# Iterative pseudo-inverse: first products written to the opposite half of the partitions, interleaved with second products of another sample

### Which function is being tuned?

```python
def moore_penrose_iter_pinv(x, iters=6):
    abs_x = jnp.abs(x)
    z = jnp.swapaxes(x, -1, -2) / (jnp.max(abs_x.sum(-1)) * jnp.max(abs_x.sum(-2)))
    I = jnp.eye(x.shape[-1], dtype=x.dtype)
    for _ in range(iters):
        xz = x @ z
        z = 0.25 * z @ (13.0 * I - xz @ (15.0 * I - xz @ (7.0 * I - xz)))
    return z
...
attn2_inv = moore_penrose_iter_pinv(attn2, 6)
out = attn1 @ (attn2_inv @ (attn3 @ v))
```

### What was edited?

- The first product of a head reads its half of the partitions and writes the other half of the PSUM bank (`across`). The scaled copy C crosses over too: two ScalarE instructions of half the partitions each, instead of one, and in the last step all 64 columns instead of the last 16.
- VectorE forms G from C instead of W, on the half where C and B now lie; the next W is formed there as well. So a head changes sides at every step and is back after six.
- The order of issue goes from batches of four samples to slots of one sample: in slot j TensorE issues the first products of sample-step j alternately with the second products of sample-step j - 2, and then at most two tail pieces. VectorE does the end of step j - 2, then G of j, then its tail pieces; ScalarE does the copy of j, then its tail pieces.
- The scale `SC` moves out of the last step's constants into a column of `zr`.

```diff
...
@@ -1591,14 +1593,24 @@
         clear(nc, [S["red"], Z["setup"], Z["dve_chain"]])
 
         TOTAL = GROUPS * STEPS
+        LAG = 2
+        assert SL == 2 * LAG
+        across = [(sides[0][1], sides[1][1]), (sides[1][1], sides[0][1])]
 
 
         def tail(t, back):
             r, s = divmod(t - back, STEPS)
             return SL * (r - 1) + s if 1 <= r <= GROUPS and s < SL else None
 
-        BACK = {"heads": 0, "divide": 0, "o_turn": 1, "project": 2, "add": 2, "norm": 3, "y_turn": 4, "logits": 5, "store": 5}
-        END = TOTAL + STEPS + 3
+        AT = {"project": (0, 2), "heads": (1, 0), "o_turn": (2, 1), "y_turn": (2, 4), "logits": (3, 5),
+              "add": (0, 2), "divide": (1, 0), "norm": (2, 3), "store": (3, 5)}
+
+        def tails(j, use):
+            t, i = divmod(j, SL)
+            return tail(t, AT[use][1]) if AT[use][0] == i else None
+
+        SLOTS = TOTAL * SL
+        END = (TOTAL + STEPS + 3) * SL
 
         with nc.Block() as block:
             @block.sync
@@ -1643,32 +1655,38 @@
                     link(dve.tensor_tensor(row, row, tb[n % SL][0:N, 0:D], ALU.add))
                     norm_stats(dve, link, row, yst[n % SL], ymv[n % SL], N, Z["var"])
 
-                for t in range(END):
+                def step_end(x):
+                    t, s = divmod(x, SL)
                     r, k = divmod(t, STEPS)
-                    if r < GROUPS:
-                        for s in range(SL):
-                            dve.wait_ge(Z["a_ps"], SL * t + s + 1)
-                            dve.scalar_tensor_tensor(gg[s][:], w[r % 2][s][:], LINEAR, tiles(b[s]), ALU.mult, ALU.add)\
-                               .then_inc(Z["g"], 1)
-                    for use, what in (("norm", norm), ("store", store), ("divide", divide), ("add", add)):
-                        n = tail(t, BACK[use])
+                    dve.wait_ge(Z["n_ps"], x + 1)
+                    if k < STEPS - 1:
+                        dve.scalar_tensor_tensor(w[r % 2][s][:], tiles(b[s]), QUARTIC, cc[s][:], ALU.mult, ALU.add)\
+                           .then_inc(Z["wn"], 1)
+                    else:
+                        if r:
+                            dve.wait_ge(Z["o_ps"], SL * (r - 1) + s + 1)
+                        for i, rows in sides:
+                            last = dve.scalar_tensor_tensor(
+                                zr[s][rows, :, HD * i:HD * i + HD], tiles(b[s])[rows, :, LR:LM],
+                                QUARTIC, cc[s][rows, :, LR:LM], ALU.mult, ALU.add)
+                        last.then_inc(Z["zr"], 1)
+
+                def cubed(x):
+                    s = x % SL
+                    dve.wait_ge(Z["c"], x + 1)
+                    dve.wait_ge(Z["a_ps"], x + 1)
+                    dve.scalar_tensor_tensor(gg[s][:], cc[s][:], LINEAR / 3.25, tiles(b[s]), ALU.mult, ALU.add)\
+                       .then_inc(Z["g"], 1)
+
+                for j in range(END):
+                    if LAG <= j < SLOTS + LAG:
+                        step_end(j - LAG)
+                    if j < SLOTS:
+                        cubed(j)
+                    for use, what in (("add", add), ("divide", divide), ("norm", norm), ("store", store)):
+                        n = tails(j, use)
                         if n is not None:
                             what(n)
-                    if r < GROUPS:
-                        for s in range(SL):
-                            dve.wait_ge(Z["n_ps"], SL * t + s + 1)
-                            dve.wait_ge(Z["c"], SL * t + s + 1)
-                            if k < STEPS - 1:
-                                dve.scalar_tensor_tensor(w[r % 2][s][:], tiles(b[s]), QUARTIC, cc[s][:], ALU.mult, ALU.add)\
-                                   .then_inc(Z["wn"], 1)
-                            else:
-                                if r:
-                                    dve.wait_ge(Z["o_ps"], SL * (r - 1) + s + 1)
-                                for i, rows in sides:
-                                    last = dve.scalar_tensor_tensor(
-                                        zr[s][rows, :, HD * i:HD * i + HD], tiles(b[s])[rows, :, LR:LM],
-                                        QUARTIC / SC, cc[s][rows, :, LR:LM], ALU.mult, ALU.add)
-                                last.then_inc(Z["zr"], 1)
                 dve.wait_ge(Z["lg"], B)
 
             @block.scalar
@@ -1677,43 +1695,47 @@
                     act.wait_ge(w_in[r % 2][s], 16 * (r // 2 + 1))
                     act.mul(w[r % 2][s][:], wr[r % 2][s][:, :, 0:LM], cinv[:]).then_inc(Z["w"], 1)
 
+                def other_side(x):
+                    t, s = divmod(x, SL)
+                    r, k = divmod(t, STEPS)
+                    if k:
+                        act.wait_ge(Z["wn"], SL * ((STEPS - 1) * r + k - 1) + s + 1)
+                    else:
+                        act.wait_ge(Z["w"], SL * r + s + 1)
+                        if r:
+                            act.wait_ge(Z["zr"], SL * (r - 1) + s + 1)
+                    for here, there in across:
+                        last = act.mul(cc[s][there, :, :], w[r % 2][s][here, :, :], 3.25)
+                    last.then_inc(Z["c"], 1)
+
                 for s in range(SL):
                     scaled(0, s)
-                for t in range(END):
+                for j in range(END):
+                    t, s = divmod(j, SL)
                     r, k = divmod(t, STEPS)
-                    if r < GROUPS:
-                        for s in range(SL):
-                            ws = w[r % 2][s]
-                            if k:
-                                act.wait_ge(Z["wn"], SL * ((STEPS - 1) * r + k - 1) + s + 1)
-                            else:
-                                act.wait_ge(Z["w"], SL * r + s + 1)
-                                if r:
-                                    act.wait_ge(Z["zr"], SL * (r - 1) + s + 1)
-                            if k < STEPS - 1:
-                                act.mul(cc[s][:], ws[:], 3.25).then_inc(Z["c"], 1)
-                            else:
-                                act.mul(cc[s][:, :, LR:LM], ws[:, :, LR:LM], 3.25 / SC).then_inc(Z["c"], 1)
-                    n = tail(t, BACK["o_turn"])
-                    if n is not None:
-                        act.wait_ge(Z["oT_ps"], n + 1)
-                        turned(act, tb[n % SL], oT0[n % SL], oT1[n % SL], T_AT).then_inc(Z["oT"], 1)
-                    n = tail(t, BACK["y_turn"])
-                    if n is not None:
-                        act.wait_ge(Z["yT_ps"], n + 1)
-                        turned(act, tb[n % SL], yT0[n % SL], yT1[n % SL], T_AT).then_inc(Z["yT"], 1)
+                    if j < SLOTS:
+                        other_side(j)
+                    for use, done, ready, o0, o1 in (("o_turn", "oT_ps", "oT", oT0, oT1), ("y_turn", "yT_ps", "yT", yT0, yT1)):
+                        n = tails(j, use)
+                        if n is not None:
+                            act.wait_ge(Z[done], n + 1)
+                            turned(act, tb[n % SL], o0[n % SL], o1[n % SL], T_AT).then_inc(Z[ready], 1)
                     if k == 4 and r + 1 < GROUPS:
-                        for s in range(SL):
-                            scaled(r + 1, s)
+                        scaled(r + 1, s)
 
             @block.tensor
             def _(pe):
-                def each_head(lhs, rhs, out, a, onto):
-                    for q in range(PAIRS):
-                        for _, k in sides:
-                            last = pe.matmul(out[k, q * LM + a:(q + 1) * LM], lhs[k, q, 0:LR], rhs[k, q, a:LM],
-                                             start=(q == 0 and not onto), stop=True, skip_group_check=True)
-                    return last
+                def square(x, q, here, there):
+                    t, s = divmod(x, SL)
+                    m = w[t // STEPS % 2][s]
+                    return pe.matmul(b[s][there, q * LM:(q + 1) * LM], m[here, q, 0:LR], m[here, q, :], start=(q == 0), stop=True,
+                                     skip_group_check=True)
+
+                def fourth(x, q, here):
+                    t, s = divmod(x, SL)
+                    a = 0 if t % STEPS < STEPS - 1 else LR
+                    return pe.matmul(b[s][here, q * LM + a:(q + 1) * LM], gg[s][here, q, 0:LR], gg[s][here, q, a:LM],
+                                     start=False, stop=True, skip_group_check=True)
 
                 def heads(n):
                     r, s = divmod(n, SL)
@@ -1747,27 +1769,34 @@
                     pe.matmul(o, yT0[s][:], sw0[:], start=True, stop=False)
                     pe.matmul(o, yT1[s][:], sw1[:], start=False, stop=True).then_inc(Z["lg_ps"], 1)
 
-                for t in range(END):
-                    r, k = divmod(t, STEPS)
-                    if r < GROUPS:
-                        for s in range(SL):
-                            ws = w[r % 2][s]
-                            if k:
```

(43 more changed lines are left out.)

### What did one profiled run look like?

The page is one execution under the profiler, slowest core; times in us unless marked ns, Lnnn a source line. Parts: engine busy times, 40 slices in busy tenths (PEclk is TensorE's granted clock), DMA queues, the critical chain, the costliest instruction groups (busy, mean ns, idle before and its releaser), DMA issues. The chain is left out here.

```text
span 3129.3 us, 105165 instructions
## 1 busy us (share of the span) xinstructions
PE 2756.6 (88%) x44860; PEld 2561.8 (82%) x44860; DVE 2008.3 (64%) x5033; ACT 1346.4 (43%) x3306; POOL 619.9 (20%) x1014
## 2 busy tenths in 40 slices
PE   6689999999999756995599999899999999963998
PEld 6678888888888645995599999799999999953997
DVE  7466766666666464554388888677777777741333
ACT  5245555555555302442266666433333333301443
POOL 1112121212211124552011111000000000022553
PEclk9789999999999757998699999799999999956999
DMA  7300000000000026562111111221111111014553
GB/s 228 95 1 2 2 2 2 2 2 2 2 2 2 1 71 194 175 171 87 66 65 68 68 65 71 76 76 54 37 48 50 53 40 46 15 58 162 173 172 108
DMA packets 90558, 204.34 MB, mean 65 GB/s; under 512 B 12994, under 2 KB 52780, under 8 KB 87751
## 3 DMA queue, kind: packets, MB, share of 16 engines
q1 hardware_dynamic: 79729, 177.53, 17.2%
q0 software_dynamic: 10368, 20.10, 3.0%
HBM read 147.15 MB, written 51.91 MB: 64 GB/s over the span
## 5 line engine op out<-in xcount | busy, mean ns | idle before, releaser
L1714 PE MATMUL banks<-l_w 48*48 48x64 f32 x9216 | 290.2, 222 | 14.3 <-ACT l_w L1678 14.0
L1714 PEld LDWEIGHTS banks<-l_w 48*48 48x48 f32 x9216 | 280.3, 125 | 14.7 <-ACT l_w L1678 14.2
L1714 PE MATMUL banks<-l_g 48*48 48x64 f32 (+1 forms) x9216 | 277.5, 217 | 0.0
L1714 PEld LDWEIGHTS banks<-l_g 48*48 48x48 f32 x9216 | 264.2, 124 | 7.5 <-issue 4.1
L1062 ACT ACTIVATE f_hT<-banks,f_w1s 128x128 f32<-128x128 f32 x648 | 178.9, 376 | 202.4 <-PE banks L1088 202.4
L1651 DVE SCALAR_TENSOR_TENSOR l_g<-l_w,banks 128x384 f32<-128x384 f32 x384 | 211.5, 554 | 55.9 <-PE banks L1714 20.4
L1694 ACT ACTIVATE l_c<-l_w 128x384 f32<-128x384 f32 x320 | 163.8, 523 | 178.8 <-DVE l_w L1662 133.7
L1098 PE MATMUL banks<-f_w2s,f_hT 128*128 x1296 | 239.0, 335 | 0.0
L1098 PEld LDWEIGHTS banks<-f_w2s,f_hT 128*128 128x128 f32 x1296 | 207.7, 190 | 12.8
L479 DVE TENSOR_REDUCE l_nm<-banks 93x12 f32<-93x1116 f32 x64 | 84.3, 1316 | 191.8 <-PE banks L630 191.8
L1662 DVE SCALAR_TENSOR_TENSOR l_w<-banks,l_c 128x384 f32<-128x384 f32 x320 | 173.1, 556 | 32.2 <-PE banks L1714 11.7
(11 more groups left out here) (352 smaller groups left out, 6757.8 us busy)
## 6 DMA issues: line engine op xcount, KB each, us to landing
f_w1s<-f_w SPq DMA_DIRECT2D x108, 579.0 KB, 4.0
landmark_p<-l_p1T SPq DMA_DIRECT2D x64, 279.0 KB, 2.8
l_pT<-landmark_p SPq DMA_DIRECT2D x64, 279.0 KB, 2.8
landmark_w<-l_w SPq DMA_DIRECT2D x64, 195.0 KB, 3.1
l_wr<-landmark_w SPq DMA_DIRECT2D x64, 195.0 KB, 3.8
f_w2s<-f_w SPq DMA_DIRECT2D x16, 576.0 KB, 7.6
rows<-h SPq DMA_DIRECT2D x2, 4557.0 KB
pe_xa<-img SPq DMA_DIRECT2D x8, 1024.0 KB, 6.7
```

The costliest lines, as they stand in the source:

```text
L1714: last = pe.matmul(out[k, q * LM + a:(q + 1) * LM], lhs[k, q, 0:LR], rhs[k, q, a:LM], start=(q == 0 and not onto), stop=True, skip_group_c ...
```

### What were the times without the change?

| what | value |
|---|---|
| time, median of 3 runs | 3123.64 us (3121.8 to 3126.58) |
| the profiled execution's own time | 3131.12 us |
| its span | 3129.3 us |
| TensorE matmul (PE) busy, whole span | 2756.6 us, 88% |
| VectorE (DVE) busy, whole span | 2008.3 us, 64% |
| ScalarE (ACT) busy, whole span | 1346.4 us, 43% |
| granted TensorE clock, whole span | 0.915 of full |
| first to last product of line 1714 | 2039.6 to 2735.7 us |

### What was expected?

It took TensorE to bound the stage of about 696 us: 450 us products, 128 us tails and 45 us waits make about 625 us, 70 us less, so 3053 us for the kernel, range 3005 to 3135 us.

### Faster or slower?

Run time went up by 4.9%.

The changed kernel takes 3282.47 us (median of 4 runs, 3275.72 to 3289.03) against 3124.25 us before: a ratio of 1.049, with a 95% interval of 1.0465 to 1.0523. It is 158 us slower. Nearly all of that lies in the stage of the pseudo-inverse: the second products run from 2045.3 to 2893.2 us, 848 us, where they ran for 692 us before, 156 us more.

A forecast was written before the change was run, and what follows sets the result against it.

The forecast's parts named there:

- the other 128 us are the tails, which stay: TensorE in the pseudo-inverse stage: of about 696 us, the 128 us outside the line 1714 products were to remain unchanged.
- 24.4 ns a record: TensorE's products: the weight-loading cost that remains however well streaming overlaps, from 16-column products, against about 30.8 ns a record before.
- 450 us of products: TensorE in the stage: 18,432 records at 24.4 ns, where the products took 568 us before.
- 45 us of waits: Stage: estimated waits with three engines near 500 to 580 us, a two-slot lag and tails in uneven slots.
- The overlap: TensorE's products: alternating all four array quarters instead of two overlaps streaming, giving 578 us with tails, 118 us less.
- The rival named for a slower result: Quarters sharing rows don't overlap: products stay 568 us, hand-over adds 0.1 us in 384 slots, about 3160 us; slower 0.22.
- VectorE's forms: VectorE in the stage: work unchanged, 518 us busy, so it binds nearly as hard as TensorE.
- the crossing copies: ScalarE in the stage: each half copy costs what the whole did, 402 us; the engine about 490 us.

### Why was the prediction wrong?

**The main cause.** The changed kernel is slower because TensorE ran at 1.2 GHz in nearly the whole stage of the pseudo-inverse: the granted clock there is 0.50, where the kernel before had 0.93 to 0.98 in most windows of 100 us. A sample-step takes 2.21 us on average, and 1.48 us in the only 10 us at the full clock; before it took 1.80 us. The stage begins at 0.50 in both kernels; before, the clock rose within some 5 us, and in the changed kernel it stayed there but for those 10 us. Two parts of the change keep it down, and only together do they account for all of it: the small tail products stand behind every sample instead of behind four, and all four quarters of the array work at once. With the four quarters alone undone the kernel took 3290 to 3396 us, with the tails alone put back behind four samples 3216 us, with both undone 3080 us, and only in the last did the clock stay up (windows at 1.00 through most of the stage). Why four quarters keep the clock down is not shown; that the array is done before its next operands are ready is a possible reason, no more.

**The step that failed: the clock was taken as given.** The forecast took "the other 128 us are the tails, which stay", and 24.4 ns a record, from a trace at a clock of 0.93, and so took for granted that a TensorE with less to do keeps the clock of a TensorE that was 100% busy. In its sum the stage was 450 us of products, 128 us of tails and 45 us of waits, about 625 us. It took 848 us: 384 x 1.28 = 491 us of products and 357 us of everything else, tails and waits together, where 173 us were forecast. The heads of one sample went from 1.18 to 2.09 us. A hint stood in the profile of before: in seven of the eight slices in which TensorE is 3 to 6 tenths busy the clock reads 5 to 8.

```profile
PE   6689999999999756995599999899999999963998
...
PEclk9789999999999757998699999799999999956999
```

It is no more than a hint, since in the changed kernel's stage TensorE reads 9 tenths busy at a clock of 5. The Trainium skill's page "TensorE: Matmul & The Clock Gate" says of this, in the section "Part 1: The HAM clock gate", that "the default state is throttled, and activity releases the throttle". The traces agree in part: the kernel before rose from 0.50 to 1.00 as its products ran on end, but a window of 100 us that the profile shows 100.00 us busy stayed at 0.50.

**The overlap: right in kind, too small in size.** The forecast said that the four quarters would overlap and cost 24.4 ns a record, a bound taken from the length of a run of 16-column products, which loads the same weights. From start to start those took about 23 ns, and 64-column products in two quarters about 28 ns. In four quarters a record takes 27 ns at half the clock and 14 ns at the full clock (48 records in 0.67 us, in a kernel with extra first products at a clock of 1.00). The bound was not one. The Trainium skill's page "TensorE: Matmul & The Clock Gate" reports such overlap of tiles in its section "Part 3: Packing small matmuls". The trace agrees: four records start within 20 ns. Had the clock held, a stage of about 384 x 1.48 = 570 us would be my estimate, from five slots without `heads`; with four quarters and the tails gathered, 40 slots at the full clock took 1.50 us each. ScalarE, busy 4.82 of the 5 us in the one window at 1.00, would then probably set the pace.

**The rival named for a slower result was the wrong one.** It said that quarters sharing rows would not overlap and that the short lag would add 0.1 us a slot, 3160 us. The quarters overlapped. The lag, the crossing and the issue in slots are not what made it slower: with those kept, but first and second products apart and the tails gathered, a slot takes 1.64 to 1.72 us in windows at the full clock, less than 1.79 us before.

**Two other terms held.** VectorE's forms kept their length (557 and 546 ns against 556 and 554), and the crossing copies took 400.6 us where 402 was forecast. Neither engine bound the stage at the lower clock: in mid stage VectorE was 60% busy and ScalarE 56%.

### What carries over to other kernels?

Before making the array's work denser, ask what clock TensorE will then be granted: a packed, finely alternated schedule with small products in every short slot can hold it at half speed, as it did here, and then the work that isn't packed costs more too (2.09 us in place of 1.18 us for one sample's heads). Read the granted clock of the stage first in any comparison, and compare the time of a unit of work within windows of one clock level; that tells a worse schedule from a slower clock. Where the clock is the trouble, gathering the small work into fewer, longer stretches is worth trying before the packing is given up: here that alone gave back 66 us, and with the products unpacked 202 us.

### What did the runs show of the hardware that was not expected?

- TensorE can look 100% busy in the profile and still be held at 1.2 GHz: the window of 2200 to 2300 us reads 100.00 us busy at a granted clock of 0.50. Busy time is a union of overlapping records, and doesn't tell what the clock will do.
- A less busy TensorE can hold the full clock. Before the first tails, the kernel with two quarters at a time and gathered tails had TensorE busy 20.18 of 25 us at a granted clock of 1.00, the changed kernel 33.70 of 35 us at 0.50.
- More work can raise the clock. With half of the first products issued twice the clock over the span was 0.855, with all of them 0.893 (one run), and with none 0.800; the time still rose, from 3282 to 3328 and 3386 us. With first and second products both issued twice it was 0.838 (one run), so the amount of work does not decide it.
- Four 48 x 48 by 48 x 64 products in the four quarters of the array, in fp32, run together: at the full clock about 14 ns a record from start to start, against about 28 ns with two quarters, though each record has a weight load of its own in the trace.
